# Codebook layer: one norm product per tile from summed squares, and a reordered head

## The diff under test

VectorE doubles the scale and bias of the normalisation, in a small new buffer, in place of the codes; so the tokens are doubled, and the norm is scaled by a quarter. After the square GpSimd adds the two halves, and one product with the ones makes the norm. VectorE squares the codes in two parts, and TensorE starts on each when it is ready. The sums of the codes' squares go to the second PSUM buffer, ScalarE copies them after the first four tiles' normalisation, and TensorE waits for that copy only ahead of the second tile's products.

```diff
@@ -1375,14 +1375,16 @@
         def sb(name, shape, dt):
             return ctx.enter_context(nc.sbuf_tensor(name, shape, dt))
 
-        E2 = sb("E2", [P, CC, K], F32)
+        E = sb("E1", [P, CC, K], F32)
         Esq = sb("Esq", [P, CC, K], F32)
         nee = sb("nee", [P, K], F32)
+        twice = sb("twice1", [P, 2, CC], F32)
         ones = sb("ones1", [P, P], F32)
         aggr = sb("aggr1", [P, CC, 2], F32)
         cols = sb("cols1", [P, 8, 2], F32)
         xt = sb("xt1", [P, RING, CC, P], F32)
         xsq = sb("xsq1", [P, RING, CC, P], F32)
+        xss = sb("xss1", [P, RING, P], F32)
         nxx = sb("nxx", [P, RING, 1], F32)
         nd = sb("nd", [P, RING, K], F32)
         best = sb("best", [P, RING, 8], F32)
@@ -1400,10 +1402,12 @@
         e_in = sem("l1_codes_in")
         ones_ready = sem("l1_ones")
         e_step = sem("l1_code_steps")
+        twice_ready = sem("l1_twice")
         ee_done = sem("l1_ee")
         nee_ready = sem("l1_nee")
         xt_ready = sem("l1_xt")
-        sq_ready = sem("l1_xsq")
+        sq_step = sem("l1_xsq")
+        sq_ready = sem("l1_xss")
         d_done = sem("l1_products")
         nxx_ready = sem("l1_nxx")
         nd_ready = sem("l1_nd")
@@ -1419,7 +1423,7 @@
 
         @block.sync
         def _(sp):
-            sp.dma_start(E2[:, :, :], codes.rearrange("(c p) k -> p c k", p=P)).then_inc(e_in, 16)
+            sp.dma_start(E[:, :, :], codes.rearrange("(c p) k -> p c k", p=P)).then_inc(e_in, 16)
             load_weights(sp)
             sp.wait_ge(zeros_set, 1)
             per = zeros.shape[1]
@@ -1439,7 +1443,11 @@
             def square(i):
                 b = i % RING
                 pool.wait_ge(xt_ready, i + 1)
-                nc.gpsimd.tensor_tensor(xsq[:, b, :, :], xt[:, b, :, :], xt[:, b, :, :], ALU.mult).then_inc(sq_ready, 1)
+                nc.gpsimd.tensor_tensor(xsq[:, b, :, :], xt[:, b, :, :], xt[:, b, :, :], ALU.mult).then_inc(sq_step, 1)
+                if i >= RING:
+                    pool.wait_ge(d_done, i - RING + 1)
+                pool.wait_ge(sq_step, i + 1)
+                nc.gpsimd.tensor_tensor(xss[:, b, :], xsq[:, b, 0, :], xsq[:, b, 1, :], ALU.add).then_inc(sq_ready, 1)
 
             def add_codes(i):
                 xi = X[:, :, i * P:(i + 1) * P]
@@ -1465,9 +1473,8 @@
         @block.scalar
         def _(act):
             gn_act(act, eps_col)
-            act.wait_ge(ee_done, KB)
-            nc.scalar.activation(nee[:, :], D[:, 0, :, :].rearrange("p k n -> p (k n)"), ACT.Copy, scale=-1.0).then_inc(nee_ready, 1)
             gn_wait(act)
+            act.wait_ge(twice_ready, 1)
 
             def norm(r, b, first):
                 i = r * RING + b
@@ -1475,7 +1482,7 @@
                     act.wait_ge(d_done, r * RING + (b - RING + 1))
                 for c in range(CC):
                     ins = nc.scalar.activation(xt[:, b, c, :], X[:, c, ds(r * (RING * P) + b * P, P)], ACT.Identity,
-                                               scale=cols[:, 0, c:c + 1], bias=cols[:, 1, c:c + 1])
+                                               scale=twice[:, 0, c:c + 1], bias=twice[:, 1, c:c + 1])
                 ins.then_inc(xt_ready, 1)
 
             def token_norms(r, b, first):
@@ -1483,10 +1490,13 @@
                 act.wait_ge(d_done, r * RING + (b + 1))
                 if not first:
                     act.wait_ge(nd_ready, r * RING + (b - RING + 1))
-                nc.scalar.activation(nxx[:, b, :], px[:, b % 2, 0:1], ACT.Copy, scale=-1.0).then_inc(nxx_ready, 1)
+                nc.scalar.activation(nxx[:, b, :], px[:, b % 2, 0:1], ACT.Copy, scale=-0.25).then_inc(nxx_ready, 1)
 
             for b in range(RING):
                 norm(0, b, True)
+            act.wait_ge(ee_done, KB)
+            nc.scalar.activation(nee[:, :], D[:, 1, :, :].rearrange("p k n -> p (k n)"), ACT.Copy, scale=-1.0).then_inc(nee_ready, 1)
+
             def copy_codes(r, b, first):
 
                 act.wait_ge(qt_done, r * RING + (b + 1))
@@ -1516,13 +1526,11 @@
         def _(pe):
             gn_pe(pe)
             pe.wait_ge(ones_ready, 1)
-            pe.wait_ge(e_step, 1)
             for k in range(KB):
+                pe.wait_ge(e_step, k + 1)
                 for c in range(CC):
-                    last = nc.tensor.matmul(D[:, 0, k, :], ones[:, :], Esq[:, c, k * NT:(k + 1) * NT], start=(c == 0), stop=(c == CC - 1))
+                    last = nc.tensor.matmul(D[:, 1, k, :], ones[:, :], Esq[:, c, k * NT:(k + 1) * NT], start=(c == 0), stop=(c == CC - 1))
                 last.then_inc(ee_done, 1)
-            pe.wait_ge(nee_ready, 1)
-            pe.wait_ge(e_step, 2)
 
             def products(r, b, early):
 
@@ -1531,12 +1539,11 @@
                 if not early:
                     pe.wait_ge(nxx_ready, r * RING + (b - 1))
                     pe.wait_ge(nd_ready, r * RING + (b - 1))
-                for c in range(CC):
-                    nc.tensor.matmul(px[:, b % 2, 0:1], xsq[:, b, c, :], ones[:, 0:1], start=(c == 0), stop=(c == CC - 1))
+                nc.tensor.matmul(px[:, b % 2, 0:1], xss[:, b, :], ones[:, 0:1], start=True, stop=True)
                 for k in range(KB):
                     part = slice(k * NT, (k + 1) * NT)
                     for c in range(CC):
-                        last = nc.tensor.matmul(D[:, b % 2, k, :], xt[:, b, c, :], E2[:, c, part], start=(c == 0), stop=(c == CC - 1))
+                        last = nc.tensor.matmul(D[:, b % 2, k, :], xt[:, b, c, :], E[:, c, part], start=(c == 0), stop=(c == CC - 1))
                 last.then_inc(d_done, 1)
 
             def transpose(r, b, early):
@@ -1549,6 +1556,8 @@
                 last.then_inc(qt_done, 1)
 
             for b in range(RING):
+                if b == 1:
+                    pe.wait_ge(nee_ready, 1)
                 products(0, b, b < 2)
             for b in range(RING):
                 products(1, b, False)
@@ -1563,10 +1572,11 @@
         @block.vector
         def _(dve):
             gn_vec(dve)
+            nc.vector.tensor_scalar(out=twice[:, :, :], in0=cols[:, 0:2, :], scalar1=2.0, scalar2=None, op0=ALU.mult).then_inc(twice_ready, 1)
             dve.wait_ge(e_in, 16)
-            nc.vector.tensor_tensor(Esq[:, :, :], E2[:, :, :], E2[:, :, :], ALU.mult).then_inc(e_step, 1)
-            dve.wait_ge(e_step, 1)
-            nc.vector.tensor_scalar(out=E2[:, :, :], in0=E2[:, :, :], scalar1=2.0, scalar2=None, op0=ALU.mult).then_inc(e_step, 1)
+            for k in range(KB):
+                part = slice(k * NT, (k + 1) * NT)
+                nc.vector.tensor_tensor(Esq[:, :, part], E[:, :, part], E[:, :, part], ALU.mult).then_inc(e_step, 1)
 
             dve.wait_ge(nee_ready, 1)
 
```

## The program it belongs to

```python
def _L1_conv_ref(x, embeddings):          # embeddings: [256, 1024]
    xf = x.reshape(-1, 256)
    dis = sum(xf*xf, -1, keepdims=True) + sum(embeddings*embeddings, 0, keepdims=True) - 2.0 * xf @ embeddings
    indices = argmin(dis, -1)
    return take(embeddings.T, indices, axis=0).reshape(x.shape)
```

## The kernel as it stood

| | |
|---|---|
| median of 3 runs | 2444.99 us (2444.67 to 2446.86) |
| the profiled execution: time, span | 2444.52 us, 2442.7 us |
| busy: TensorE, VectorE, ScalarE, GpSimd | 2229.4, 1980.4, 1412.8, 298.2 us |
| granted TensorE clock, mean of the span | 0.958 |
| distance products (L1539) | the first starts at 1705.1, the last at 1837.1 us of the span |
| layer 1 as a whole | from 1687.9 to about 1851 us |
| GpSimd's square of a tile (L1442), its add of the codes (L1447), its gather instruction (L1458) | 0.61, 0.74, 0.98 us each |

### Profiler output for the unedited kernel

One profiled execution on the slowest core, in us unless ns is written; L12 is line 12 of the kernel. 1 busy time (PEld: TensorE's weight loads), 2 busy tenths in 40 slices (PEclk: granted clock), 3 DMA queues, 4 the chain that ended last, 5 costly groups with the idle time before them and its releaser, 6 DMA issues. The chain is left out here.

```text
span 2442.7 us, 54490 instructions
## 1 busy us (share of the span) xinstructions
PE 2229.4 (91%) x20562; PEld 1027.2 (42%) x20563; DVE 1980.4 (81%) x2331; ACT 1412.8 (58%) x1877; POOL 298.2 (12%) x298
## 2 busy tenths in 40 slices
PE   4979999999799999999999999997996797988799
PEld 1434344444343333333333333333554465865333
DVE  5998879789699999999999999995894434844733
ACT  5342223320399999999999999991222113843522
POOL 5000000000000000000000000000451322644000
PEclk9989999999899999999999999998998898988899
DMA  5010012100520000000000000005311455435101
GB/s 223 1 22 33 9 48 48 46 18 1 119 52 10 11 11 11 11 11 11 10 11 11 11 10 11 4 10 215 140 32 58 155 181 188 148 120 168 27 1 69
DMA packets 90330, 138.99 MB, mean 57 GB/s; under 512 B 35425, under 2 KB 67297, under 8 KB 87649
## 3 DMA queue, kind: packets, MB, share of 16 engines
q1 hardware_dynamic: 80608, 104.07, 13.3%
q0 software_dynamic: 9472, 31.47, 4.3%
HBM read 88.32 MB, written 47.19 MB: 55 GB/s over the span
## 5 line engine op out<-in xcount | busy, mean ns | idle before, releaser
L1201 ACT ACTIVATE prob<-S 128x1024 f32<-128x1024 f32 x1024 | 950.9, 1066 | 59.6 <-PE S L1236 46.2
L1340 DVE TENSOR_TENSOR acc<-acc,prob 128x1024 f32<-128x1024 f32 x800 | 927.5, 1227 | 1.2 <-ACT prob L1201 1.2
L1236 PE MATMUL S<-Qst,Kst 128*32 128x512 f16 x8216 | 541.3, 380 | 21.5 <-ACT prob L1201 18.6
L1262 PE MATMUL PO<-prob,V 128*32 128x512 f32 x4096 | 532.2, 594 | 8.1 <-DVE X L1309 8.1
L1236 PEld LDWEIGHTS S<-Qst,Kst 128*32 128x32 f16 x8216 | 216.3, 97 | 468.7 <-issue 218.8
L435 PE MATMUL PT<-xflat,wreg 128*128 128x512 f16 x1440 | 317.0, 382 | 0.0
L847 DVE SCALAR_TENSOR_TENSOR X<-qpad,wd,X 128x1024 f32<-128x1024 f32 (+2 forms) x192 | 231.8, 1277 | 9.7 <-ACT X L542 9.2
L389 PE MATMUL PT<-xflat,wreg 128*128 128x512 f16 x960 | 218.7, 388 | 15.2 <-DVE wreg L788 8.2
L435 PEld LDWEIGHTS PT<-xflat,wreg 128*128 128x128 f16 x1440 | 140.4, 97 | 179.4 <-issue 8.0
L1262 PEld LDWEIGHTS PO<-prob,V 128*32 128x32 f32 x4096 | 126.5, 110 | 112.0 <-DVE X L1309 12.0
L1177 POOL TENSOR_TENSOR X<-X,rsum 128x512 f32 (+1 forms) x16 | 32.6, 2037 | 987.4 <-DVE rsum L1324 987.4
(11 more groups left out here) (353 smaller groups left out, 2449.0 us busy)
## 6 DMA issues: line engine op xcount, KB each, us to landing
qkv_by_expert<-qkvy SPq DMA_DIRECT2D x40, 384.0 KB, 3.2
Qst<-q_parts SPq DMA_DIRECT2D x68, 128.0 KB, 2.9
Kst<-k_parts SPq DMA_DIRECT2D x32, 256.0 KB, 12.0
wreg<-L_conv_W_dram SPq DMA_DIRECT2D x2, 3200.0 KB, 26.7
qkvw<-qkv_w_dram SPq DMA_DIRECT2D x2, 3072.0 KB, 15.4
attended_by_expert<-zeros SPq DMA_DIRECT2D x5, 1024.0 KB, 32.2
projxs<-attended_by_expert SPq DMA_DIRECT2D x40, 128.0 KB, 2.1
X<-x_dram SPq DMA_DIRECT2D x4, 1024.0 KB, 8.9
```

The lines of the kernel that those rows point to most:

```text
L1201: nc.scalar.activation(prob[:, k % PRING, :, :], S[:, k % RING, :, :], ACT.Exp, scale=SPLIT2).then_inc(exp_done, 1)
L1236: last = nc.tensor.matmul(S[r:r + HD, k % RING, hh, :], Kst[:, g * HG + h, m * P + r:m * P + r + HD], Qst[:, g, h, :], start=True, stop=True)
L1262: last = nc.tensor.matmul(PO[h * HD:(h + 1) * HD, :], V[:, m, (g * HG + h) * HD:(g * HG + h + 1) * HD], prob[:, u % PRING, h % 2, :], star ...
L1340: nc.vector.tensor_tensor(dst, a, prob[:, (g * UN + u) % PRING, :, :], ALU.add).then_inc(dve_add, 1)
```

## Forecast, written ahead of the run

The prediction took TensorE, then VectorE where it also takes statistics, to bound the codebook layer's steady part. Gains of 7.0 us in the head and 6.2 us in the loop, less 0.7 us, gave 2432.5 us, range 2429.0 to 2437.5.

## Measured

The kernel needs nearly the same time, 0.49% less.

The changed kernel takes 2430.43 us (median of 5 runs, 2430.11 to 2435.74) against 2444.67 us (5 runs, 2439.94 to 2446.86). The ratio of the means is 0.9951, 95% interval 0.994 to 0.9962; at 2444.67 us that is 12.0 us less, between 9.3 and 14.7. The medians are 14.2 us apart.

What follows compares the result with a forecast made beforehand.

Steps and rivals of the forecast that it cites:

- TensorE bounds the loop and a product of one column costs its weight loads: Codebook layer's steady part: TensorE never rests; one norm product instead of two cuts its 4.10 us round by 0.22 us.
- VectorE becomes the limit at 3.92 us where it takes statistics: Steady tiles with group statistics: VectorE's 3.92 us a round becomes the limit, so 22 tiles gain 0.18 us each.
- GpSimd's add fits in its idle time: Codebook layer's loop: GpSimd's extra add, at most 0.61 us, fits beside 11.41 us busy of 20.
- The pause in the head goes, and the first tile starts at once: Layer's head: sums start about 1.1 us sooner, TensorE goes straight on, first tile ends about 7.0 us sooner.
- The clock is back at 0.50 after the pause, so that the first tile takes 6.36 us: Head before the change: clock falls from 1.00 to 0.50 after TensorE's pause; without the pause the first tile takes 3.9 us.
- The clock rises 4.7 us after the sums begin: Changed head: the clock rises 4.7 us after TensorE's start, as before, so the sums end near 1700.3.
- The first gather lands late beside the weight loads, 0.7 us: Codebook layer: the first gather now lands beside the weight loads, for which 0.7 us was taken off the gain.

## Looking back

### Why the prediction was right in its total, and where its steps failed

The time measured, 2430.43 us, lies inside the range of 2429.0 to 2437.5 us and 2.1 us under the 2432.5 us that was named. The gain has two causes that add up, each measured alone. With one norm product per tile and nothing else changed the kernel took 2437.17 us (0.9972 of before, 6.8 us less); with the head reordered and nothing else changed it took 2437.91 us (0.9977, 5.6 us less); with both 2430.43 us (0.9951, 12.0 us less). The main cause is TensorE's shorter round: 31 tiles took 119.32 us in place of 126.24, which is 6.92 us, in two of the three traces with one product a tile, and 119.91 us in the third, where TensorE waited once for a gather. The head gave 3.5 to 3.7 us against executions of the unchanged kernel that kept their clock in it, and 7.4 us against the one that lost it.

**TensorE bounds the loop and a product of one column costs its weight loads: right.** Half of the four norm loads, 0.22 us, was to go from each 4.10 us round. The round became 3.88 us, and 6.92 us over 31 tiles is 0.22 us for each.

**VectorE becomes the limit at 3.92 us where it takes statistics: wrong.** The prediction took VectorE's busy time in a stretch of 20 us, 19.10 us, as 3.92 us for each round of 4.10 us. But VectorE's work repeats every four tiles, and 20 us are one period of 16.4 us and 3.6 us more, in which it happened not to wait. By stretch (busy PE, PEld, DVE, ACT, POOL, clock, DMA share, GB/s), one period of the kernel before and one of the changed kernel:

```profile
1788.77:1805.18 16.41, 16.41 (x58) 8.56 (x58) 15.51 (x19) 5.20 (x17) 9.13 (x13) 1.00 0.12 32
```

```profile
1780.45:1795.96 15.51, 15.51 (x50) 7.66 (x50) 15.34 (x18) 5.21 (x17) 10.91 (x17) 1.00 0.12 34
```

15.51 us for four tiles is 3.88 us a tile, no more than TensorE's new round, and it fell to 15.34 when VectorE waited less: its instructions that follow one another overlap a little, and behind a wait they do not. What its work needs without a wait is read from starts. Timeline of VectorE in the changed kernel:

```profile
1780.45 1.28 DVE L1590 SCALAR_TENSOR_TENSOR nd<-D,nxx,nee 128x1024 f32<-128x1024 f32 x1 [0.18 <-issue]
...
1785.17 1.26 DVE L1590 SCALAR_TENSOR_TENSOR nd<-D,nxx,nee 128x1024 f32<-128x1024 f32 x1
...
1788.68 1.27 DVE L1590 SCALAR_TENSOR_TENSOR nd<-D,nxx,nee 128x1024 f32<-128x1024 f32 x1
...
1792.19 1.27 DVE L1590 SCALAR_TENSOR_TENSOR nd<-D,nxx,nee 128x1024 f32<-128x1024 f32 x1
...
1795.96 1.28 DVE L1590 SCALAR_TENSOR_TENSOR nd<-D,nxx,nee 128x1024 f32<-128x1024 f32 x1 [0.17 <-issue]
```

A round without idle time is 3.51 us, the one with statistics 4.72 us. Four rounds are 3 x 3.51 + 4.72 = 15.25 us, under TensorE's 4 x 3.88 = 15.52. VectorE falls behind for one round and has caught up by the fourth, where it waits again, and TensorE's rounds stay at 3.88 us; that the second PSUM buffer bridges the late round is how the kernel is built, and was not tested. So the loop was worth 6.92 us and not 6.2.

**GpSimd's add fits in its idle time: right.** It takes 0.45 us a tile (0.61 at most had been assumed), GpSimd was busy 14.04 us of 20, and TensorE's rounds are the same 3.88 us wherever the transposes are in them (in the first tiles, where they are not, 3.66 us in place of 3.88). VectorE pays nothing for it: the distances took 1274 ns on average with the add (1280 before) and the maximum 1209 ns (1208 before). The gathers' instructions took 0.98 us as before. In the head both paid. GpSimd's first square took 1.11 us and its first add 1.31 us while VectorE squared the codes, 0.61 and 0.45 us later on, and VectorE's second half of the squaring took 1.64 us, against 1.22 us in the two other traces of the reordered head. In one of these, with a pause put back ahead of the first tile, GpSimd's first square (1.67 us) began during that half and its first add, after VectorE had finished, took 0.45 us. The Trainium skill, GPSIMD Engine Reference, section Key points, says that GpSimd shares its SBUF interfaces with VectorE and contends with instructions of it that have two SBUF inputs; by that rule the squaring of the codes, which reads them twice, is such an instruction, and the trace agrees.

**The pause in the head goes, and the first tile starts at once: right, at about half of the gain ascribed to it.** The prediction took 7.0 us for a head without TensorE's wait and with sums that start on half of the squares. Together with one load pair less this is worth 3.5 to 3.7 us: the head takes 16.15 us, and 19.68 and 19.84 us in two more executions of the unchanged kernel. Against the execution with 19.68 us this is 2.66 us of pause, 0.53 us of earlier start, 0.30 us between the first norm and the first tile and 0.04 us in the sums, together 3.53 us. The sums were to start about 1.1 us sooner; in this trace VectorE waited 0.47 us for the codes to arrive, and in the other two of the reordered head the start was 1.1 us sooner than in that execution.

**The clock is back at 0.50 after the pause, so that the first tile takes 6.36 us: true of one execution, wrong as a rule.** The prediction took the slow first tile, and with it nearly half of the head's 7.0 us, from one trace. Of three executions of the unchanged kernel that were profiled, one lost the clock in that pause (head 23.51 us, layer 163.55 us), two did not (159.77 and 159.95 us), and a kernel with the same head and a pause of 3.19 us kept it too. The two that kept it ran on another chip than the kernels with an edit, and the first one's chip is not on record, so a difference between chips is not ruled out. Where it fell, norm and products of the first tile took 7.21 us in place of 4.11 and 4.12 us, so the fall cost 3.1 us; the other 0.7 us of that longer head are sums that began 0.35 us later and ran up to 0.4 us longer. In none of the three traces without a pause there did the clock fall, and so the reordered head can save the 3.1 us only in executions that would have paid it. The layer's gain is thus 13.6 us against the execution with the fall and 9.8 to 10.0 us against the two without.

**The clock rises 4.7 us after the sums begin: wrong in its form.** After the load of the codes is issued the sums began at 6.2 to 7.7 us and the rise came at 10.9 to 12.3 us, without order between the two: with the head alone the sums began at 6.22 us and the rise came at 11.8, with the whole change at 6.79 and at 10.9. What the rise kept to was the clock's fall after the work of layer 0: it came 13.65 us after that fall in all eight traces. An earlier start can thus be lost again at the low clock: with the head alone the sums took 6.26 us, with the whole change 5.54. The Trainium skill, TensorE: Matmul & The Clock Gate, section What's actually happening, says that the clock gate's window is free-running and "doesn't reset when your kernel starts"; these traces agree, with a rise that wandered by 1.1 us between three executions of the unchanged kernel (11.2, 11.5 and 12.3 us).

**The first gather lands late beside the weight loads, 0.7 us: right in kind, seen once.** In the profiled execution of the change TensorE waited once in the loop for it:

```profile
1721.76 0.44 PE L1555 MATMUL T<-consts,quant 128*128 128x128 f32 x2 [0.36 <-DMA quant<-codes_t_dram,idx]
```

The 31 tiles took 119.91 us there and 119.32 us in the same kernel with a 1.11 us pause put back ahead of the first tile, so the wait cost 0.59 us. The slowest of its 32 gathers landed 8.2 us after its issue, against 7.0 us in the kernel with the pause and 6.6 us in the kernel before, where TensorE did not wait; the median was 2.8 us in all three. That the weight loads by DMA delayed it is inferred from the DMA share of 0.98 at that time (1711 to 1721 us) and was not tested.

So the total is right with two terms mis-sized, and for executions that keep their clock part of the agreement is luck: the loop was taken 0.7 us too small (6.2, measured 6.92), and the head 3.4 us too large (7.0, measured 3.6). The forecast of 12.5 us less stands between the layer's 9.8 to 10.0 and its 13.6 us. The difference of the whole kernels, 12.0 us by the means and 14.2 by the medians, holds something from the untouched parts too: with the same code ahead of it, layer 1 began between 1686.23 and 1691.05 us. Whether the mean gain is nearer 10 or 13 us is not settled by these runs; it depends on how often the unchanged kernel loses its clock in the head, and one in three executions is too few to tell.

### What to carry to other kernels

Where TensorE is busy all the time, a product with one column costs its weight loads like any other; adding two operands on an engine with time to spare, so that one product serves for two, gave 0.22 us a tile. For the question of which engine is next to bound a loop, take a whole number of its periods: a stretch of 20 us, not a multiple of the 16.4 us in which VectorE's work repeats, gave 3.92 us a tile where the whole period gave 3.88. Then take the distances between starts where the engine doesn't wait: they gave 3.81 us a tile (15.25 us for four), because instructions overlap there that do not behind a wait. And before a clock change in a profile is entered in a sum, see it in a second and third profile of the same kernel: one near a pause may belong to the execution, or to the chip, and not to the kernel.

### What the runs showed of the hardware that was not expected

- A pause of TensorE of 2.66 us was followed by the clock at 0.50 (1.2 GHz) in one execution and at 1.00 (2.4 GHz) in two others of the same program; one of 3.19 us was followed by 1.00.
- After the last product of layer 0 the clock fell between 2.8 and 1.3 us ahead of the load of the codes, and rose between 10.9 and 12.3 us after it, in eight traces with the same work ahead. Where the fall came early the rise came early too: from the fall to the rise it was 13.65 us in all eight (read from stretches of a quarter of a microsecond, by the mean clock of the stretch in which it changed), whether the sums began 6.2 or 7.7 us after the load. For the first trace of the kernel before and then for the changed kernel, the stretches of the fall and of the rise:

```profile
1686.44:1686.94 0.50, 0.00 (x0) 0.00 (x0) 0.00 (x0) 0.00 (x0) 0.00 (x0) 0.65 0.00 0
...
1699.94:1700.44 0.50, 0.50 (x2) 0.31 (x1) 0.00 (x0) 0.00 (x0) 0.00 (x0) 0.69 0.46 197
```

```profile
1687.63:1688.13 0.50, 0.00 (x0) 0.00 (x0) 0.50 (x2) 0.00 (x0) 0.00 (x0) 0.73 0.00 0
...
1701.13:1701.63 0.50, 0.50 (x2) 0.17 (x1) 0.00 (x0) 0.00 (x0) 0.50 (x2) 0.61 1.71 737
```

- GpSimd's first add of two halves took 1.31 us and its first square 1.11 us in the changed kernel, while VectorE was squaring the codes; later ones took 0.45 and 0.61 us. VectorE's second half of that squaring took 1.64 us, against 1.22 us in two other traces of the same head. GpSimd's delay cost nothing, as TensorE was still at the sums.
